# Attention's new rows and their moments kept in SBUF for the experts, and the fourth chunk of a group turned behind the value products

**Profiler page.** The page is one execution under the profiler, slowest core; times in us unless marked ns, Lnnn a source line. Parts: engine busy times, 40 slices in busy tenths (PEclk is TensorE's granted clock), DMA queues, the critical chain, the costliest instruction groups (busy, mean ns, idle before and its releaser), DMA issues. The chain is left out here.

```text
span 2958.9 us, 78585 instructions
## 1 busy us (share of the span) xinstructions
PE 2513.8 (85%) x30119; PEld 1677.8 (57%) x30119; DVE 2247.4 (76%) x4695; ACT 2025.5 (68%) x2825; POOL 1585.5 (54%) x984
## 2 busy tenths in 40 slices
PE   6982499999999999999999999648852999999365
PEld 4651277777777777777777777538730233333165
DVE  4764589989889889889888998566664887774465
ACT  3552589999898988989988999417741466666121
POOL 3550577777777777777777777237721010010064
PEclk9995699999999999999999999859975799999678
DMA  5994633233423343334323331211144433320413
GB/s 185 311 291 115 121 85 90 72 79 80 96 69 77 77 96 78 73 83 87 79 69 85 86 83 34 84 49 51 52 121 107 68 68 68 63 52 20 122 40 90
DMA packets 286242, 270.36 MB, mean 91 GB/s; under 512 B 74552, under 2 KB 263576, under 8 KB 285848
## 3 DMA queue, kind: packets, MB, share of 16 engines
q1 hardware_dynamic: 273648, 238.06, 33.0%
q0 software_dynamic: 7168, 14.69, 1.7%
q10 hardware_dynamic: 5056, 12.61, 1.3%
HBM read 189.15 MB, written 75.52 MB: 89 GB/s over the span
## 5 line engine op out<-in xcount | busy, mean ns | idle before, releaser
L1099 POOL TENSOR_TENSOR attention_prob<-attention_prob,attention_side 128x1024 f32<-128x1024 f32 x512 | 1118.9, 2187 | 364.9 <-ACT attention_prob L1192 364.6
L1230 DVE CUSTOM_DVE_ANT_0 attention_prob<-attention_s_ps,attention_away 128x1602 f32<-128x1602 f32 x512 | 935.2, 1827 | 170.5 <-PE attention_s_ps L1142 121.0
L1192 ACT ACTIVATE attention_prob<-attention_prob,attention_lowest 128x1602 f32<-128x1602 f32 x512 | 837.0, 1635 | 129.1 <-DVE attention_lowest L1230 124.8
L1152 PE MATMUL attention_t_ps<-ident,attention_prob 128*128 128x128 f32 (+1 forms) x6656 | 864.4, 278 | 21.5 <-POOL attention_prob L1099 9.1
L1152 PEld LDWEIGHTS attention_t_ps<-ident,attention_prob 128*128 128x128 f32 (+1 forms) x6656 | 716.4, 141 | 218.4 <-issue 179.3
L1203 ACT COPY attention_turned_sb<-attention_t_ps 128x512 f32<-128x512 f32 x1024 | 542.6, 580 | 66.4 <-PE attention_t_ps L1152 66.2
L1166 PE MATMUL attention_o_ps<-attention_turned_sb,attention_values 128*8 128x128 f32 x13312 | 459.1, 273 | 0.0
L1245 DVE TENSOR_TENSOR attention_turned_sb<-attention_t_ps,attention_side_t 128x512 f32<-128x512 f32 (+1 forms) x640 | 426.9, 684 | 20.9 <-PE attention_t_ps L1152 20.9
L1166 PEld LDWEIGHTS attention_o_ps<-attention_turned_sb,attention_values 128*8 128x8 f32 x13312 | 311.7, 89 | 77.0 <-ACT attention_turned_sb L1203 53.5
L837 DVE CUSTOM_DVE_ANT_0 attention1late_waste<-attention1late_a_ps,attention1late_away 128x449 bf16<-128x449 f32 x512 | 298.1, 624 | 57.0 <-PE attention1late_a_ps L709 53.7
L800 ACT ACTIVATE attention1late_prob<-attention1late_b_ps 128x1024 f32<-128x1024 f32 (+1 forms) x256 | 262.1, 1024 | 115.7 <-PE attention1late_b_ps L740 109.0
(11 more groups left out here) (236 smaller groups left out, 2604.3 us busy)
## 6 DMA issues: line engine op xcount, KB each, us to landing
attention_mask<-in_mask SPq DMA_DIRECT2D x32, 800.5 KB, 6.0
k_stack<-context_part SPq DMA_DIRECT2D x48, 400.2 KB, 6.2
attention_side<-in_side SPq DMA_DIRECT2D x32, 512.0 KB, 3.9
v_rows<-context_v_stage SPq DMA_DIRECT2D x16, 832.0 KB, 5.7
attention_values<-v_rows SPq DMA_DIRECT2D x64, 208.0 KB, 2.5
attention_queries<-q_stack SPq DMA_DIRECT2D x64, 192.0 KB, 4.6
context_ctx_t<-in_ctx_t ACTq DMA_DIRECT2D x14, 800.5 KB, 7.7
attention_keys<-k_stack SPq DMA_DIRECT2D x64, 150.2 KB
```

The source lines that it names most:

```text
L1099: nc.gpsimd.tensor_tensor(prob[:, n % NSLOT, 0:GT * P], prob[:, n % NSLOT, 0:GT * P], side[:, qt], ALU.mult).then_inc(weighted, 1)
L1152: last = nc.tensor.transpose(t_ps[0:m, bank, j * P:(j + 1) * P], prob[:, (step * HG + j) % NSLOT, kt * P:kt * P + m], ident[:])
L1192: nc.scalar.activation(prob[:, n % NSLOT], prob[:, n % NSLOT], ACT.Exp, bias=lowest[:, u:u + 1], scale=-1.0, accum_out=total[:, u:u + 1]). ...
L1230: nc.vector.tensor_tensor_reduce(prob[:, n % NSLOT].rearrange("p (a k) -> p a k", a=2), s_ps[:, :, 0:HALF], away[:, qt].rearrange("p (a k) ...
```

**Starting point.**

| what | value |
|---|---|
| median of 3 runs | 2962.87 us |
| the profiled execution: its own time, its span | 2961.28 us, 2958.9 us |
| busy over the span: TensorE, VectorE, ScalarE, GpSimd | 85%, 76%, 68%, 54% |
| first attention, 400 to 1890 us (1490 us): TensorE, VectorE, ScalarE, GpSimd busy | 1474, 1330, 1334, 1118 us |
| second attention, 2380 to 2755 us (375 us): TensorE, VectorE, ScalarE busy | 347, 259, 248 us |
| TensorE's granted clock in the two | 1.00, 0.97 |

**Task.**

```python
x = x + tanh(g_xattn[0]) * L0_xattn(layernorm(x), ctx, ctx, side, mask)    # 16 heads, softmax, then times side
x = x + tanh(g_ffn[0])   * L0_experts(layernorm(x))                        # 8 experts, best two of each row
x = x + tanh(g_xattn[1]) * L1_xattn(layernorm(x), ctx, ctx, mask1)
x = x + tanh(g_ffn[1])   * L1_experts(layernorm(x))                        # 8 experts, best one
# layernorm(x) = (x - mean) / sqrt(var + 1e-5), over the 128 of a row
```

**Patch.** First and second attention write the new rows into one SBUF tensor that lives through the whole run, and take means and variances tile by tile as they are finished; the experts use both from there, and their loads, bn_stats and bn_aggr go, as do attention's stores. A third version of attention, for masks that the second one doesn't cover, is not on this run's path; it loads the rows into the kept tensor at its end. In first attention's walk, which gives every engine its order, a group's chunks beyond the third are turned behind the value products.

```diff
+    kept["x"] = kept["whole_run"].enter_context(nc.sbuf_tensor("kept_x", [P, NT, P], F32))
+    kept["moments"] = kept["whole_run"].enter_context(nc.sbuf_tensor("kept_moments", [P, NT, 2], F32))
...
 # second attention, SyncE and VectorE
-                            sp.dma_start(x_new_rows[(b - 1) * QT:b * QT].rearrange("t p d -> p t d"), x_new[:, (b - 1) % 2]).then_inc(x_stored[(b - 1) % 2], 16)
...
+                    sp.wait_ge(moments_made, B)
...
-                        if b >= 2:
-                            dve.wait_ge(x_stored[b % 2], b // 2 * 16)
...
+                        dve.wait_ge(finished, b + 1)
+                        for qt in range(QT):
+                            last = nc.vector.bn_stats(stats[:, qt], x_new[:, b * QT + qt])
+                        last.then_inc(stats_made, 1)
+                        dve.wait_ge(stats_made, b + 1)
+                        for qt in range(QT):
+                            last = nc.vector.bn_aggr(moments[:, b * QT + qt], stats[:, qt])
+                        last.then_inc(moments_made, 1)
...
 # first attention: the walk
             if turn and step < TSTEPS:
-                for pos in range(*GROUP[j]):
+                for pos in range(*GROUP[j])[:TRING]:
                     turn(step * KT + pos)
...
             if value and 0 < q <= 4 * TSTEPS:
                 was, i = divmod(q - 1, 4)
                 for pos in range(*GROUP[i]):
                     value(was * KT + pos)
+            if turn and step < TSTEPS:
+                for pos in range(*GROUP[j])[TRING:]:
+                    turn(step * KT + pos)
             if unit and unit_late and q + AHEAD < TUNITS:
                 unit(q + AHEAD)
+            if step and j == 3 and step % NG == 0 and measure:
+                measure(step // NG - 1)
...
 # first attention, SyncE and VectorE
-                def store(b, qt):
-                    sp.wait_ge(finished, b * QT + qt + 1)
-                    sp.dma_start(x_new_rows[b * QT + qt], x_new[:, qt]).then_inc(x_stored[qt], 16)
...
+                def measure(i):
+
+                    dve.wait_ge(finished, i + 1)
+                    nc.vector.bn_stats(stats[:], x_new[:, i]).then_inc(stats_made, 1)
+                    dve.wait_ge(stats_made, i + 1)
+                    nc.vector.bn_aggr(moments[:, i], stats[:]).then_inc(moments_made, 1)
...
 # experts, SyncE and VectorE
-                for n in range(NX):
-                    sp.dma_start(x_in[:, n * TPX:(n + 1) * TPX], x_rows[n * TPX:(n + 1) * TPX].rearrange("j p d -> p j d")).then_inc(x_loaded[n], 16)
...
-                for n in range(NX):
-                    dve.wait_ge(x_loaded[n], 16)
-                    for j in range(n * TPX, (n + 1) * TPX):
-                        last = nc.vector.bn_stats(stats[:, j], x_in[:, j])
-                last.then_inc(stats_made, 1)
-                dve.wait_ge(stats_made, 1)
-                for j in range(NT):
-                    last = nc.vector.bn_aggr(moments[:, j], stats[:, j])
-                last.then_inc(moments_made, 1)
-                dve.wait_ge(moments_made, 1)
```

More of the change, by code:

```diff
@@ L119, in constants @@
     ident, gates, late_only = kept["ident"], kept["gates"], kept["late_only"]
+    kept["whole_run"] = ExitStack()
+    kept["x"] = kept["whole_run"].enter_context(nc.sbuf_tensor("kept_x", [P, NT, P], F32))
+    kept["moments"] = kept["whole_run"].enter_context(nc.sbuf_tensor("kept_moments", [P, NT, 2], F32))
     with ExitStack() as ctx:
@@ L544, in late_attention @@
         wo, bo = c.sb("wo", [P, P]), c.sb("bo", [P, P])
-        x_old, x_new = c.sb("x_old", [P, 2, QT, P]), c.sb("x_new", [P, 2, QT, P])
+        x_old, x_new, moments = c.sb("x_old", [P, 2, QT, P]), kept["x"], kept["moments"]
+        stats = c.sb("stats", [P, QT, 6])
         a_ps = c.ps("a_ps", [P, SLOTS, BANK])
@@ L555, in late_attention @@
         queries_in = [c.sem(f"queries_in{r}") for r in range(KRING)]
-        values_in, x_in, x_stored, low_in = ([c.sem(f"{n}{r}") for r in range(2)] for n in ("values_in", "x_in", "x_stored", "low_in"))
+        values_in, x_in, low_in = ([c.sem(f"{n}{r}") for r in range(2)] for n in ("values_in", "x_in", "low_in"))
+        stats_made, moments_made = c.sem("stats_made"), c.sem("moments_made")
         values_made, x_ready = c.sem("values_made"), c.sem("x_ready")
@@ L854, in project @@
                         dve.wait_ge(x_ready, b + 1)
-                        if b >= 2:
-                            dve.wait_ge(x_stored[b % 2], b // 2 * 16)
-                        nc.vector.scalar_tensor_tensor(out=x_new[:, b % 2], in0=a_ps[:, slot_of("project", b), 0:QT * P].rearrange("p (t d) -> p t d", t=QT),
+                        nc.vector.scalar_tensor_tensor(out=x_new[:, b * QT:(b + 1) * QT], in0=a_ps[:, slot_of("project", b), 0:QT * P].rearrange("p (t d) -> p t d", t=QT),
                                                        scalar=gates[:, layer:layer + 1], in1=x_old[:, b % 2], op0=ALU.mult, op1=ALU.add).then_inc(finished, 1)
+                        dve.wait_ge(finished, b + 1)
[6 more added lines that the diff above has]
+                        last.then_inc(moments_made, 1)
                     walk(unit, None, None, None, turn, None, project)
@@ L903, in outs, with walk @@
         return step * (NA if by_act(kt) else NV) + sum(by_act(k) == by_act(kt) for k in ORDER[:pos]) + 1
-    def walk(unit=None, turn=None, value=None, collect=None, turn_o=None, rows=None, project=None, unit_late=False):
+    def walk(unit=None, turn=None, value=None, collect=None, turn_o=None, rows=None, project=None, measure=None, unit_late=False):
         for n in range(AHEAD):
@@ L953, in weighed_attention @@
         wo, bo = c.sb("wo", [P, P]), c.sb("bo", [P, P])
-        x_old, x_new = c.sb("x_old", [P, QT, P]), c.sb("x_new", [P, QT, P])
+        x_old, x_new, moments = c.sb("x_old", [P, QT, P]), kept["x"], kept["moments"]
+        stats = c.sb("stats", [P, 6])
         s_ps, t_ps, o_ps = c.ps("s_ps", [P, 2, 2 * BANK]), c.ps("t_ps", [P, TRING, BANK]), c.ps("o_ps", [P, BANK])
@@ L959, in weighed_attention @@
         values_in = [c.sem(f"values_in{g}") for g in range(NG)]
-        queries_in, side_in, side_t_in, x_in, x_stored = (
-            [c.sem(f"{n}{q}") for q in range(QT)] for n in ("queries_in", "side_in", "side_t_in", "x_in", "x_stored"))
+        queries_in, side_in, side_t_in, x_in = (
+            [c.sem(f"{n}{q}") for q in range(QT)] for n in ("queries_in", "side_in", "side_t_in", "x_in"))
+        stats_made, moments_made = c.sem("stats_made"), c.sem("moments_made")
         mask_in, away_made, x_ready = c.sem("mask_in"), c.sem("away_made"), c.sem("x_ready")
@@ L1052, in _ @@
                         load_keys(b + 1, 2)
-                    store(b, 0)
                     if more:
@@ L1063, in _ @@
                         load_values(b + 1, 3)
-                    store(b, 1)
                     if more:
                         load_x(b + 1, 1)
-                for qt in range(QT):
-                    sp.wait_ge(x_stored[qt], B * 16)
+                sp.wait_ge(moments_made, B * QT)
             @block.gpsimd
@@ L1270, in project @@
                     dve.wait_ge(x_ready, i + 1)
-                    if b:
-                        dve.wait_ge(x_stored[qt], b * 16)
-                    nc.vector.scalar_tensor_tensor(out=x_new[:, qt], in0=t_ps[:, bank_of("project", i), 0:P], scalar=gates[:, 0:1],
+                    nc.vector.scalar_tensor_tensor(out=x_new[:, i], in0=t_ps[:, bank_of("project", i), 0:P], scalar=gates[:, 0:1],
                                                    in1=x_old[:, qt], op0=ALU.mult, op1=ALU.add).then_inc(finished, 1)
-                walk(unit, turn, None, collect, turn_o, None, project)
+                def measure(i):
[3 more added lines that the diff above has]
+                    nc.vector.bn_aggr(moments[:, i], stats[:]).then_inc(moments_made, 1)
+                walk(unit, turn, None, collect, turn_o, None, project, measure=measure)
 def attention_phase(nc, kept, w, layer, k_stack, v_rows, q_stack, x_rows, x_new_rows,
@@ L1348, in attention_phase @@
         o_out, o_turned, inverse_made, o_normed = (c.sem(n) for n in ("o_out", "o_turned", "inverse_made", "o_normed"))
+        kept_in, stats_made, moments_made = c.sem("kept_in"), c.sem("stats_made"), c.sem("moments_made")
+        stats = c.sb("stats", [P, NT, 6])
         rows_turned, rows_out, projected, finished = (c.sem(n) for n in ("rows_turned", "rows_out", "projected", "finished"))
@@ L1480, in _ @@
                         sp.wait_ge(x_stored[qt], B * 16)
+                    sp.dma_start(kept["x"][:], x_new_rows.rearrange("j p d -> p j d")).then_inc(kept_in, 16)
+                    sp.wait_ge(moments_made, 1)
             @block.gpsimd
@@ L1683, in _ @@
                     looped(dve, 0, B, lambda b, last: walk(b, last, unit, turn, None, None, step_end))
+                    dve.wait_ge(kept_in, 16)
+                    for j in range(NT):
```

(19 more changed lines are left out.)

**After the run.** Run time went down by 0.52%.

The changed kernel takes 2944.86 us (median of 6 runs, 2941.58 to 2949.38) against 2960.06 us before (6 runs): a ratio of 0.9948, 95% interval 0.9935 to 0.9961, 15 us faster. The profiled execution took 2944.42 us, its span is 2942.5 us. The prediction was 2912 us, 2897 to 2934.

What follows compares the result with a forecast made beforehand. First attention was taken as bound by TensorE, busy 1474 of 1490 us. Savings of 33 (late turn) + 10 and 9.5 (boundaries) - 2 (second attention) made 50.5 us less: 2912 us, range 2897 to 2934.

Steps and rivals of the forecast that it cites:

- First attention, from which 33 us were expected: First attention: turning the last chunk behind the value products covers TensorE's bank wait, 33 us of 35 expected.
- the 50.5 us forecast: Whole kernel: 33 + 10 + 9.5 - 2 = 50.5 us less, about 2912 us.
- the boundaries: Starts of both experts phases: bn_stats, bn_aggr and part of the store's landing go, 10 and 9.5 us less.
- means and variances fit in first attention's idle time: VectorE in first attention: under 0.5 us a tile fits, as over 1 us is idle in a step.
- 0.27 us of wait in each of 128 steps make 35 us: First attention, last chunk's four turns: TensorE waits 0.27 us for a bank; over 128 steps 35 us.
- the step read for the forecast: First attention near 1009 us: twelve turns take 1.53 us, sixteen 2.31, so the last four hide 0.27 us of wait.
- The way to the other side that the forecast named: First attention: late chunk delays VectorE's mask and TensorE's scores, 0.8 us lost a step, about 3010 us; slower: 0.03.
- The 2 us allowed for means and variances in second attention: Second attention: moments return as VectorE work (busy 259 of 375 us), 2 us allowed as cost.

**Why the prediction was wrong.**

Forecast was 50 us less; 15 us were measured, outside the range.

**The main cause.** First attention, from which 33 us were expected, became 2.9 us longer (1552.1 to 1555.0 us), for two reasons. The late turn (a group's fourth chunk, turned behind the value products) is worth 11.5 us and not 33: as the only edit of the kernel before it gave 1540.6 us. And the means and variances that the same change put on VectorE at the end of each query tile, which the forecast put at nothing, used that gain up and more. With the late turn and no bn_stats and bn_aggr in the attentions first attention took 1540.5 us; with both 1555.0; with both, and the two instructions moved to gaps one and two steps later, 1541.7. So the place of 64 small instructions, 0.28 and 0.18 us each, costs 13 us; the kernel with them moved took 2933.57 us where the changed one took 2944.86.

Between the 50.5 us forecast and the 16.4 us of the two traces lie 21.4 us for the late turn (33 forecast, 11.6 from 1552.1 to 1540.5), 14.5 for the means and variances in first attention, 6.3 for those in second attention and 1.1 in the experts; on the other side the boundaries gave 4.3 us more than forecast, and the start ahead of first attention was 4.9 us shorter. That last gain belongs to no step of the forecast: it went with a higher granted clock while the queries were made (0.57 against 0.52 from 230 to 300 us), and what raised it stays open.

**How.** VectorE takes its work in order. At the end of a tile it waits about 0.5 us for the late chunk, copies it, and then has bn_stats and bn_aggr ahead of the next mask, whose scores had ended 0.67 us before the mask began (934.25 and 934.92); 0.47 of these are the two instructions. TensorE's next scores wait for that mask (0.18 us), ScalarE's exponential does, and behind the exponential stand the copies that free the banks for TensorE's next turns (0.34 us). Together that is 0.5 us for each of 32 tiles. The Trainium skill, page "TensorE: Matmul & The Clock Gate", section "Architectural detail: the array is 16× 32×32, not 1× 128×128", says that VectorE and ScalarE are strict first-in-first-out queues; the trace agrees, with that 0.67 us.

**The step that means and variances fit in first attention's idle time.** This step failed. VectorE's idle time of over 1 us a step was an average; around 930 and 1000 us of the kernel before it lies in pieces of 0.17 to 0.52 us, most of them a wait for scores. The piece where the two instructions were put, between a tile's new rows and the next mask, was 0.31 us, less than the 0.47 us that they take. So they cost 7.0 us in the old order of turns (1559.1 against 1552.1 us). In the new order VectorE spends that piece, and more, waiting for the late chunk and copying it, and they cost 14.5 us (1555.0 against 1540.5).

**The step that 0.27 us of wait in each of 128 steps make 35 us.** The wait was real, but the term was mis-sized: the late turn, alone in the kernel before, won 11.5 us (1540.6 against 1552.1). There are two reasons in the rows. A plain step became only 0.15 to 0.20 us shorter, since four turns in a run of their own take 0.59 us where four in a row of twelve take 0.49 (a third of 1.46, from their start to the value products'). And one step in four had hardly any such wait: at the end of a tile, TensorE's timeline of the kernel before has

```profile
935.06 2.08 PE L1152 MATMUL attention_t_ps<-ident,attention_prob 128*128 128x128 f32 x16
```

2.08 us for sixteen turns where the step read for the forecast has 2.31. Of 116 such groups found in the stage, 84 take 2.23 to 2.25 us to the start of what follows and 30, those at the end of a tile, 2.00 or 2.01. There the late turn pays for a run of its own and has no wait to win: with it, and the bn instructions out of the way, that step took 12.53 us against 12.40, 0.13 us more. For a tile of four steps that is 3 x 0.17 - 0.13, some 0.37 us, and 32 tiles make 12 us. One window had been read and multiplied by 128.

**The way to the other side that the forecast named.** It had VectorE wait for the late chunk before it masks, and TensorE's next scores wait for that mask, at 0.8 us lost in every step. The path is the one that the rows show, but the time lost was found around the end of a tile, with the two bn instructions on the path, some 0.5 us a tile; without them the late turn won.

**The 2 us allowed for means and variances in second attention.** It was 8.3 us (442.0 to 450.3), and 442.1 us again without the bn instructions. Each of the 16 batches pays about half a microsecond for its two bn_stats and two bn_aggr, which stand ahead of the next masks there too.

**The boundaries.** The forecast was right in kind and a little small: 13.1 and 10.7 us won against 10 and 9.5. Of the first, bn_stats and bn_aggr are 8 us (15.4 us with them back at the experts' start, 7.5 without); the other 5 are the store, the loads of x and the small bias behind them, which no run took apart.

**What reading had hidden it.** TensorE was busy for 1474 of 1490 us, before and with waits inside. The Trainium skill, page "Trainium Kernel Development and Optimization", section "Performance Expectations", calls matmul busy time a bad metric for how close a kernel is to roofline, because matmuls are pipelined; the trace agrees: under a busy share of 99% a plain step could still be made 0.15 us shorter.

**What to carry to other kernels.**

Work that is moved into "idle time" of an in-order engine has to be given a place, not an amount: look for the instruction that stands behind it, ask who waits for that one, and put the new work behind a result that nobody needs soon; if it is small, split it over gaps that the timeline shows. A wait read in one window should be looked up in every kind of step before it is multiplied, and a turn moved out of a run pays for a run of its own. When two parts of a change lean on the same slack, time them apart.

**What the runs showed of the hardware that was not expected.**

Back to back, 32 bn_stats took 6.29 us and 32 bn_aggr 2.22 us: their starts lie 0.20 and 0.07 us apart, though each is listed with about 0.27 and 0.15 us, so they overlap. One of each by itself between other work is listed with 0.28 and 0.18 us, and the pair, in which bn_aggr waits for bn_stats, put 0.47 us between a copy and the next mask (934.45 to 934.92).

A small load landed much sooner without large ones beside it: the bias of the first experts 2.6 us after its issue instead of 6.6.

The granted clock in second experts' first 60 us was 0.70 in the kernel before (and with the late turn as its only edit), 0.67 in the changed one, 0.64 with the old order of turns and with bn_stats and bn_aggr moved, and 0.59 with them back at the experts' start, though the work there is nearly the same; the stage took 194.5, 195.5, 197.4 and 197.2, and 202.5 us. With them back there TensorE was at the lower level (0.50, 1.2 GHz) from 2746.4 to 2762.4 us although it was busy for 14.0 of these 16 us, after 24 us in which it was busy for 0.2 and 8 in which it was busy for 3.4. What set the clock was not tried.
